# A semaphore pair for each of three one-hot pairs in the loop over extra edge tiles

**Profiler page.** The page is one execution under the profiler, slowest core; times in us unless marked ns, Lnnn a source line. Parts: engine busy times, 40 slices in busy tenths (PEclk is TensorE's granted clock), DMA queues, the critical chain, the costliest instruction groups (busy, mean ns, idle before and its releaser), DMA issues. The chain is left out here.

```text
span 1641.1 us, 26152 instructions
## 1 busy us (share of the span) xinstructions
PE 1358.5 (83%) x7423; PEld 840.1 (51%) x7424; DVE 739.0 (45%) x2435; ACT 374.4 (23%) x659; POOL 220.7 (13%) x255
## 2 busy tenths in 40 slices
PE   2566666666999879999998979999997997089996
PEld 0122333333455545555555845555555886079996
DVE  5689999998500360101002430110103776167874
ACT  0012333333100240101002420110103333044552
POOL 1000000000000120000002400000003331634332
PEclk9757777777899889999999989999998998589998
DMA  0011223232310462201204631210208511544551
GB/s 13 10 39 48 78 79 83 79 82 67 82 58 0 130 185 80 79 0 40 60 11 148 176 110 39 79 39 0 71 0 277 174 43 60 167 142 149 169 164 49
DMA packets 136356, 137.83 MB, mean 84 GB/s; under 512 B 11824, under 2 KB 128276, under 8 KB 135145
## 3 DMA queue, kind: packets, MB, share of 16 engines
q1 hardware_dynamic: 131833, 128.53, 26.0%
q0 software_dynamic: 4464, 8.59, 1.6%
HBM read 69.08 MB, written 50.63 MB: 73 GB/s over the span
## 5 line engine op out<-in xcount | busy, mean ns | idle before, releaser
L1032 PE MATMUL banks<-AT,work 128*128 (+2 forms) x3220 | 615.5, 352 | 0.0
L1032 PEld LDWEIGHTS banks<-AT,work 128*128 (+1 forms) x3220 | 313.2, 97 | 301.3 <-issue 1.5
L464 PE MATMUL win_ps<-work 128*128 128x391 f16 x747 | 230.3, 449 | 145.5 <-DVE work L372 105.6
L368 DVE TENSOR_SCALAR work<-work 128x391 f16<-128x391 f16 x747 | 238.4, 319 | 44.9 <-PE win_ps L464 43.5
L746 DVE TENSOR_SCALAR work<-banks,scale 128x446 f32<-128x446 f32 x30 | 20.5, 683 | 516.4 <-PE banks L1038 514.9
L372 DVE TENSOR_SCALAR work<-work 128x128 f16<-128x128 f16 x747 | 189.7, 254 | 0.3 <-issue 0.2
L464 PEld LDWEIGHTS win_ps<-work 128*128 128x128 f16 x747 | 64.8, 113 | 229.4 <-DVE work L372 139.5
L440 ACT ACTIVATE work<-win_ps 128x391 f16<-128x391 f32 x200 | 99.7, 498 | 300.6 <-PE win_ps L464 299.4
L718 POOL TENSOR_TENSOR agg_lo<-work,agg_hi 128x512 fp32r<-128x512 f32 (+3 forms) x75 | 80.9, 1080 | 563.0 <-ACT agg_hi L885 563.0
L870 ACT ACTIVATE work<-banks,scale 128x447 f32<-128x447 f32 (+1 forms) x40 | 25.3, 633 | 536.7 <-PE banks L1038 532.9
L1056 PE MATMUL banks<-w_hi,agg_hi 128*128 128x512 f32 (+1 forms) x250 | 103.9, 415 | 25.6 <-POOL agg_lo L718 25.6
(11 more groups left out here) (198 smaller groups left out, 1457.3 us busy)
## 6 DMA issues: line engine op xcount, KB each, us to landing
AT<-work SPq DMA_DIRECT2D x200, 97.8 KB, 3.2
AT<-in_L_ffn_w SPq DMA_DIRECT2D x16, 1024.0 KB, 6.6
h_dram<-work SPq DMA_DIRECT2D x48, 256.0 KB, 2.4
work<-agg_dram SPq DMA_DIRECT2D x24, 512.0 KB, 4.0
agg_dram<-work SPq DMA_DIRECT2D x40, 223.0 KB, 2.9
work<-h_dram SPq DMA_DIRECT2D x8, 1088.0 KB
agg_dram<-work SPq DMA_DIRECT2D x30, 223.5 KB, 3.7
slots_in<-AT SPq DMA_DIRECT2D x1, 3870.0 KB
```

The source lines that it names most:

```text
L368: dve.tensor_scalar(src_hots[:, ring, g, 0:SC], iota_row[:, 0:SC], low_of[:, bass.ds(first + g, 1)], None, ALU.is_equal)
L464: return pe.matmul(win_ps[:, q % WBUF, 0:SC], dst_hots[:, ring, g, :], src_hots[:, ring, g, 0:SC], start=first, stop=last, skip_group_chec ...
L1032: pe.matmul(banks[:, c, 0:CS[c + 1] - CS[c]], parts[n % 2][:, part, bass.ds(d, 1), :].rearrange("p a f -> p (a f)"), AT[:, bass.ds(d, 1), ...
```

**Old kernel.**

| what | before |
|---|---|
| median time of 3 runs (lowest to highest) | 1644.09 us (1642.71 to 1644.17) |
| time of the profiled execution, its span | 1642.82 us, 1641.1 us |
| TensorE, VectorE busy in the span | 83%, 45% |
| one-hot matrices of sources, L368 | 747, 319 ns each |
| one-hot matrices of destinations, L372 | 747, 254 ns each |
| matmuls of the windows, L464 | 747, 449 ns each |
| VectorE idle before L368, most of it until L464 | 44.9 us, of which 43.5 us |
| VectorE busy of the 60 us from 48 to 108 us | 45.09 us |
| VectorE busy of the 292 us from 108 to 400 us | 267.04 us |

**Reference program.**

```python
def _gcn_conv(x, W, b, row, col, norm, n_nodes):
    h = x @ W
    msg = h[col] * norm[:, None]
    return jax.ops.segment_sum(msg, row, num_segments=n_nodes) + b
...
h = relu(_gcn_conv(layernorm(x), W1, b1, row, col, norm, n))     # then twice more, with W2 and W3
x = x + (h @ Wfc + bfc)
x = x + experts(layernorm(x))      # top-1 routing to 8 experts of 256 -> 1024 -> 256, with a capacity
```

**Patch.** The extra slot's one semaphore pair `more_ready`/`more_free` becomes three pairs, one for each one-hot pair g of the group. VectorE waits for `more_free[g]` before it writes pair g, and raises `more_ready[g]` after it; TensorE waits for `more_ready[g]` before matmul g, and raises `more_free[g]` with it. The slot's memory, the order of the work on each engine and the base groups stay as they are.

```diff
-            def hots(ring, q, first, key_wait=None):
-
-                for g in range(GT):
-                    dve.tensor_scalar(src_hots[:, ring, g, 0:SC], iota_row[:, 0:SC], low_of[:, bass.ds(first + g, 1)],
-                                      None, ALU.is_equal)
-                    if g == 0 and key_wait is not None:
-                        dve.wait_ge(based, key_wait)
-                    last = dve.tensor_scalar(dst_hots[:, ring, g, :], iota_row[:, 0:P],
-                                             key_of[:, bass.ds(first + g, 1)], float(-q * P), ALU.subtract,
-                                             ALU.is_equal)
-                return last
+            def hot(ring, q, first, g, key_wait=None):
+
+                dve.tensor_scalar(src_hots[:, ring, g, 0:SC], iota_row[:, 0:SC], low_of[:, bass.ds(first + g, 1)],
+                                  None, ALU.is_equal)
+                if key_wait is not None:
+                    dve.wait_ge(based, key_wait)
+                return dve.tensor_scalar(dst_hots[:, ring, g, :], iota_row[:, 0:P],
+                                         key_of[:, bass.ds(first + g, 1)], float(-q * P), ALU.subtract,
+                                         ALU.is_equal)
...
-                hots(q % RING, q, first, None if q else d + 1).then_inc(hots_ready, 1)
+                for g in range(GT):
+                    last = hot(q % RING, q, first, g, d + 1 if q == 0 and g == 0 else None)
+                last.then_inc(hots_ready, 1)
                 with dve.If(n > 1):
                     dve.reg_mov(tile, lo)
                     with dve.Fori(1, n):
                         dve.reg_add(tile, tile, GT)
                         c = dve.snap(more, min_val=0, max_val=NW * (ET // GT + 1))
-                        dve.wait_ge(more_free, c + 1)
-                        hots(RING, q, dve.snap(tile, min_val=GT, max_val=ET - GT)).then_inc(more_ready, 1)
+                        at = dve.snap(tile, min_val=GT, max_val=ET - GT)
+                        for g in range(GT):
+                            dve.wait_ge(more_free[g], c + 1)
+                            hot(RING, q, at, g).then_inc(more_ready[g], 1)
                         dve.reg_add(more, more, 1)
...
                 with pe.If(n > 1):
                     with pe.Fori(1, n):
                         c = pe.snap(more, min_val=0, max_val=NW * (ET // GT + 1))
-                        pe.wait_ge(more_ready, c + 2)
                         for g in range(GT):
-                            mm = add(q, RING, g, False, False)
-                        mm.then_inc(more_free, 1)
+                            pe.wait_ge(more_ready[g], c + 2)
+                            add(q, RING, g, False, False).then_inc(more_free[g], 1)
                         pe.reg_add(more, more, 1)
                 add(q, q % RING, GT - 1, False, True).then_inc(win_ready, 1)
```

More of the change, by code:

```diff
@@ L243, in adjacency @@
         keys_set, turned, reach_set, ranges_set = sem("keys_set"), sem("turned"), sem("reach_set"), sem("ranges_set")
-        based, hots_ready, more_ready, more_free = sem("based"), sem("hots_ready"), sem("more_ready"), sem("more_free")
+        based, hots_ready = sem("based"), sem("hots_ready")
+        more_ready, more_free = ([sem(f"more_{state}_{g}") for g in range(GT)] for state in ("ready", "free"))
         win_ready, win_out = sem("win_ready"), sem("win_out")
@@ L385, in lower_keys @@
                 dve.wait_ge(hots_ready, d * WPT + 1)
-                dve.wait_ge(more_ready, dve.snap(more, min_val=0, max_val=NW * (ET // GT + 1)) + 1)
+                dve.wait_ge(more_ready[GT - 1], dve.snap(more, min_val=0, max_val=NW * (ET // GT + 1)) + 1)
                 dve.tensor_scalar(key_of[:, 0:ET_USED], key_of[:, 0:ET_USED], -float(WPT * P), None,
@@ L400, in block @@
                         c = dve.snap(more, min_val=0, max_val=NW * (ET // GT + 1))
-                        dve.wait_ge(more_free, c + 1)
-                        hots(RING, q, dve.snap(tile, min_val=GT, max_val=ET - GT)).then_inc(more_ready, 1)
+                        at = dve.snap(tile, min_val=GT, max_val=ET - GT)
+                        for g in range(GT):
+                            dve.wait_ge(more_free[g], c + 1)
+                            hot(RING, q, at, g).then_inc(more_ready[g], 1)
                         dve.reg_add(more, more, 1)
-            dve.sem_inc(more_ready, 1)
+            for g in range(GT):
+                dve.sem_inc(more_ready[g], 1)
             dve.sem_inc(hots_ready, 1)
@@ L457, in _ @@
             pe.sem_inc(win_ready, RING)
-            pe.sem_inc(more_free, 1)
+            for g in range(GT):
+                pe.sem_inc(more_free[g], 1)
             more = pe.alloc_register("pe_more")
```

**Predicted.** VectorE was taken to set the pace while windows are built. Some 22 us of waits before 108 us and 1 us after, less 2 us for added waits, gave about 21 us: 1644.1 - 21 = 1623 us, range 1617 to 1632 us.

**Effect.** New time over old: 0.9855, so faster.

| what | before | after |
|---|---|---|
| median time (lowest to highest), 4 runs each | 1644.13 us (1642.71 to 1644.62) | 1619.05 us (1617.91 to 1620.37) |
| ratio, 95% interval | | 0.9855 [0.9843, 0.9868] |
| the profiled execution, its span | 1642.82 us, 1641.1 us | 1620.37 us, 1618.6 us |

The kernel is 25.1 us faster, and the interval lies wholly under 1. The profiled execution of before lay 1.3 us under its median and that of after 1.3 us over it, so the two traces differ by only 22.5 us.

A forecast was written before the change was run, and what follows sets the result against it.

The forecast's parts named there:

- 22 us of waits before 108 us: VectorE's waits for the extra slot's matmuls, 24 to 108 us: of 23.4 us in 27 pieces, some 22 us can go.
- a single pair's way to TensorE and back: Extra slot's loop: the old 2.68 us trip without two pairs (0.8 us) and two matmuls (about 0.66 us), about 1.2 us.
- A trip of about 1.2 us, in which VectorE should hardly stop: Extra slot's loop: three pairs starting 0.41 us apart take about 1.2 us; nearly all of the 1.39 us idle goes.
- About 1 us is a row's end: Of VectorE's 23.4 us of waits from 24 to 108 us, about 1 us was not the slot and would stay.
- 1 us of slot waits from 108 us on: Of VectorE's 20.1 us of waits in 31 pieces from 108 to 400 us, 1 us was counted as going.
- 2 us taken off for three waits and branches per group in place of one: Extra slot's handover: the added waits and branches per group were expected to cost 2 us of the gain.
- The slow side: Each added wait stops VectorE 0.20 us: 49 extra groups cost about 29 us against 22 gained, 1651 us; chance of slower 0.04.
- The stage's gain reaches the end: The convolutions wait for the whole matrix, so about 21 us saved at VectorE's end of the stage reach the kernel's end.
- The stop once per row: VectorE's stop between statistics and next base group while registers load, like 1.17 us at 111.46; the change doesn't touch it.

**Why the prediction was right.**

The kernel took 1619.05 us where 1623 us (1617 to 1632 us) had been forecast, 25.1 us less than before instead of 21 us. The forecast counted as gone 22 us of waits before 108 us and 1 us after it, and took off 2 us for the added waits. The mechanism was the one forecast. Of the terms of the sum several were off, some one way and some the other.

In what follows a row of tiles is eight windows, an extra group is three pairs of one-hot matrices that a window with many edges takes through the one extra slot, and a trip is the time from one fill of that slot to the next.

**The main cause.** VectorE stood idle in the loop over extra groups, because the whole group of three pairs changed hands at once: it waited for three matmuls, and TensorE waited for six one-hot matrices. Handing over pair by pair lets the two overlap. One trip of the loop fell from 2.68 to 1.54 us, and VectorE's waits for these matmuls before 108 us fell from 23.4 to 1.2 us. Over the whole span its idle time before these pairs fell from 44.9 to 24.0 us, and the stage that builds the windows ended 22.9 us earlier. The runs show the cause: with TensorE starting on each pair early, but VectorE waiting for the whole group, the trip was 1.99 us and the kernel took 1627.5 us; with VectorE returning early, but TensorE waiting for the whole group, 2.00 us and 1628.1 us; with all the new semaphores but no overlap 2.82 us and 1650.6 us, against 1643.9 us for the kernel before in these comparisons.

**Each side of the handover hides two matmuls.** The prediction took a single pair's way to TensorE and back as the old trip without two pairs (0.8 us) and without two of three matmuls (0.66 us). The runs with one side split bear the second term out: either hides about 0.68 us of each 2.68 us trip.

**A trip of about 1.2 us, in which VectorE should hardly stop.** This was too low: it is 1.54 us in the longest loop. With the matmuls hidden, the loop's own return on VectorE is what is left. The trace shows that TensorE had raised the counter for pair 0 at 36.81 us, but VectorE got to the instruction that waits for it only at 37.16 us: the branch back began at 36.55 us and the first instruction behind it at 36.83 us. VectorE's idle time of 0.26 us in each trip follows. Before, that return lay hidden under the wait. In all, the first row of tiles gave 19.6 us, where its long and short waits summed to 22.4 us.

**"About 1 us is a row's end", of the 23.4 us of waits before 108 us.** None of it was. The end of the first row of tiles is put down to "issue" in the profile, and the 1 us are five waits of 0.20 us for the slot in the second row, which the change took away as well.

**1 us of slot waits from 108 us on.** Of the 31 waits there, 24 are the stops at the ends of rows. The other seven, six of 0.20 us and one of 0.61 us, sum to 1.8 us. Five of the 0.20 us waits before 108 us and six after it belong to the second and third rows of tiles, with eight extra groups each. These two rows gave 3.5 us: 2.2 us are the eleven waits, and 0.6 us the stops at their ends, which got shorter (1.17 to 0.84 and 1.13 to 0.83 us); the rest is not accounted for. Either half of the change alone makes these two rows as short: together they took 46.0 us before, 42.2 us with only TensorE's early start, 42.5 us with only VectorE's early return and 42.4 us with the whole change.

**2 us taken off for three waits and branches per group in place of one.** No such cost shows. VectorE runs 4983 instructions after and 4981 before, the two more being raised counters ahead of the loop: each wait in the loop rides on an instruction that works out an address.

**The slow side: each added wait stops VectorE for 0.20 us, and the kernel ends at 1651 us.** This did not come about. The kernel with three waits in a row and no overlap did take 1650.6 us, but by another sum: nothing gained, and 0.14 us lost per group. That the two numbers agree is chance.

**The stage's gain reaches the end.** It did. VectorE ended the stage 22.9 us earlier, and from there on both traces take 1240 us. The other 2 us of the 25.1 lie in which executions were profiled: 1.3 us under the median before, 1.3 us over it after.

**The stop once per row was rightly left out.** The ends of the second to the last row of tiles took 18.3 us before and 18.2 us after.

**How far it was luck.** The loop's return, forgotten, cost some 4 us (VectorE's idle time put down to "issue" before these pairs rose from 1.2 to 5.1 us). The slot waits that were missed (23 us were counted, 25.2 us were there) and the cost that did not come (2 us) made up for it. About 2 us of the 22.9 us are no idle time: VectorE's busy time over the span fell from 739.0 to 737.1 us, and no run shows why.

**What to carry to other kernels.**

Where two engines pass a buffer back and forth, write the trip down as a sum (fill, start, use, return, and the loop's own way back), and see which parts a finer handover lets overlap; count the waits by their length, the short ones too, since the sum over all waits of a line mixes those that the change removes with those that it can't touch. Split the handover where a wait can ride on an instruction that is already there: three counters showed no cost so, and 0.14 us per group where the three waits stood together. Before making a run-time loop longer, for a buffer chosen by a register say, look at whether it begins to fetch its own code.

**What the runs showed of the hardware.**

With a second extra slot chosen by a register, in place of split semaphores, the loop over rows of tiles grew by 24 instructions on VectorE. VectorE then stood about 4 us at each jump back of that loop (16 waits of 67.4 us in all from 108 to 400 us), and the queue that brings instructions moved 150 packets instead of 30, with two or three of them inside each stop; the kernel took 1763.1 us, 119 us more than before. The Trainium skill, in "Runtime: NRT & Kernel Launch", section "Instruction fetch mechanics", says that an engine keeps only two blocks of its program at hand and that a taken branch to a target outside them makes a fetch that execution has to wait for. The trace agrees with that in kind: the stop is at the loop's head, on one engine, with the packets beside it; no run here moved the loop's length alone to find the bound.

A run-time loop's jump back cost VectorE about 0.28 us from the branch to the next instruction (36.55 to 36.83 us after, 36.68 to 36.96 us before), with nothing to wait for. It shows only where VectorE has no wait that hides it: the trip of 1.54 us has it in its 0.26 us of idle time, and in the trip of 2.68 us it is over long before the last matmul's signal (38.32 us).
